# Latent attention: another order of ScalarE's copies and exponentials, and of VectorE's low parts and reciprocals

### Which function is being tuned?

```python
q_a = hidden_states @ q_a_w.T
q = rmsnorm(q_a, q_a_ln_w) @ q_b_w.T              # 16 heads of 128 + 64 (rotary)
ckv_full = hidden_states @ kv_a_w.T               # 64 latent + 64 rotary
kv = rmsnorm(ckv, kv_a_ln_w) @ kv_b_w.T
...
scores = jnp.einsum('bhqd,bhkd->bhqk', query, key_s) * SCALE
scores = jnp.where(causal[None, None], scores, -jnp.inf)
probs = jax.nn.softmax(scores.astype(jnp.float32), axis=-1)
attn = jnp.einsum('bhqk,bhkd->bhqd', probs, v)
return attn.transpose(0, 2, 1, 3).reshape(B, S, H * VD) @ o_w.T
```

### What was edited?

In ScalarE's step the copies of context and probabilities come ahead of the exponentials, and the context's ahead of the probabilities'. In VectorE's step the reciprocals come after both low parts. No instruction is added, dropped or resized, and every wait stays with its instruction.

```diff
@@ VectorE, in each step
                     if 0 <= step - 4 < U and step % 2:
                         add_out((step - 4) // 2)
-                    if 0 <= step - 1 < U:
-                        invert(step - 1)
                     if 0 <= step - 2 < U:
                         probs_lo(step - 2)
                     if 0 <= step - 3 < U:
                         context_lo(step - 3)
+                    if 0 <= step - 1 < U:
+                        invert(step - 1)
@@ ScalarE, in each step
                     if 0 <= step + LEAD - 3 < NAUX:
                         queries_hi(step + LEAD - 3)
+                    if 0 <= step - 3 < U:
+                        context_hi(step - 3)
+                    if 0 <= step - 2 < U:
+                        probs_hi(step - 2)
                     if 0 <= step - 1 < U:
                         exp(step - 1)
-                    if 0 <= step - 2 < U:
-                        probs_hi(step - 2)
-                    if 0 <= step - 3 < U:
-                        context_hi(step - 3)
```

### What does the profiler show before the change?

How to read it: one execution, slowest core, us unless ns; L and a number is a source line. 1 busy time by engine, 2 the same in 40 slices (tenths; PEclk the granted TensorE clock), 3 DMA queues, 4 the chain that set the end, 5 groups by cost and what they waited for, 6 DMA issues and landing times. The chain is left out here.

```text
span 689.6 us, 13182 instructions
## 1 busy us (share of the span) xinstructions
PE 583.2 (85%) x3766; PEld 517.7 (75%) x3766; DVE 497.3 (72%) x1549; ACT 446.5 (65%) x1240; POOL 360.7 (52%) x309
## 2 busy tenths in 40 slices
PE   3676799999999997489979897889948998889896
PEld 3655688888888887368868776678845897789886
DVE  5665878778768776487546544998755655899996
ACT  2625688787888888495545553633233863899995
POOL 0305245464655552044657756555347786775753
PEclk9868999999999999799999999999989999999999
DMA  9133223322342013145754773110108990034000
GB/s 296 69 137 126 66 93 89 135 77 93 102 129 89 28 28 146 53 147 168 237 192 156 278 253 108 39 30 24 32 1 272 121 154 19 1 47 63 17 17 17
DMA packets 45878, 71.56 MB, mean 104 GB/s; under 512 B 4336, under 2 KB 34928, under 8 KB 45296
## 3 DMA queue, kind: packets, MB, share of 16 engines
q1 hardware_dynamic: 44272, 66.53, 33.7%
q0 software_dynamic: 1536, 4.20, 1.9%
HBM read 51.04 MB, written 15.47 MB: 96 GB/s over the span
## 5 line engine op out<-in xcount | busy, mean ns | idle before, releaser
L1295 POOL TENSOR_TENSOR rw2l<-raw,rw2h 128x1024 fp32r<-128x1024 f32 x23 | 57.0, 2478 | 80.4 <-ACT rw2h L1214 80.4
L1856 POOL TENSOR_TENSOR pn<-ex,rs 128x384 f32<-128x384 f32 x64 | 52.8, 827 | 37.9 <-DVE rs L1791 37.8
L873 POOL TENSOR_TENSOR qt<-qt,bt 64x512 f32<-64x512 f32 x32 | 41.3, 1290 | 53.0 <-DMA bt<-st 51.6
L876 POOL TENSOR_TENSOR ql<-qt,qh 128x512 fp32r<-128x512 f32 x32 | 41.1, 1286 | 48.3 <-ACT qh L823 48.3
L184 PE MATMUL o_ps<-wvh,cxh 128*128 128x256 f32 x128 | 40.6, 318 | 21.0 <-DVE cxl L707 20.8
L1214 ACT CAST rw2h<-raw 128x1024 fp32r<-128x1024 f32 x23 | 24.2, 1050 | 36.6 <-PE rd_ps L186 24.7
L184 PEld LDWEIGHTS o_ps<-wvh,cxh 128*128 128x128 f32 x128 | 24.2, 189 | 29.6 <-DVE cxl L707 29.6
L712 DVE TENSOR_TENSOR ptl<-t_ps,pth 128x384 fp32r<-128x384 f32 x64 | 35.6, 557 | 11.7 <-ACT pth L788 9.8
L1741 ACT ACTIVATE ex<-sm,nm 128x256 f32<-128x256 f32 x64 | 33.0, 516 | 11.2 <-DVE nm L1786 10.8
L1679 PE MATMUL t_ps<-ident,pn 128*128 128x128 f32 x192 | 32.8, 280 | 8.9 <-DVE ptl L1796 8.0
L772 ACT ACTIVATE sm<-sm,least 128x128 f32<-128x128 f32 x64 | 25.7, 401 | 20.8 <-DVE least L688 20.4
(11 more groups left out here) (334 smaller groups left out, 2491.6 us busy)
## 6 DMA issues: line engine op xcount, KB each, us to landing
raw<-in_w SPq DMA_DIRECT2D x23, 512.0 KB, 3.8
raw<-in_w SPq DMA_DIRECT2D x8, 1024.0 KB, 5.1
pk<-in_pairs SPq DMA_DIRECT2D x8, 832.0 KB, 4.7
bt<-st SPq DMA_DIRECT2D x64, 64.0 KB, 2.0
qs<-heads SPq DMA_DIRECT2D x6, 512.0 KB, 16.7
kz<-heads SPq DMA_DIRECT2D x24, 128.0 KB, 11.3
expert_rows<-zero SPq DMA_DIRECT2D x1, 2944.0 KB, 15.4
xg<-expert_rows SPq DMA_DIRECT2D x23, 128.0 KB, 2.9
```

The source lines that it names most:

```text
L873: nc.gpsimd.tensor_add(qt[a % 2][rows, :], qt[a % 2][rows, :], bt[b % 2][rows, :]).then_inc(q_added, 1)
L876: nc.gpsimd.tensor_sub(ql[p % 2][:, j, c * CH:(c + 1) * CH], qt[a % 2][:], qh[p % 2][:, j, c * CH:(c + 1) * CH]).then_inc(q_lo, 1)
L1295: nc.gpsimd.tensor_sub(w2l[i % 3][:], raw2[i % 3][:], w2h[i % 2][:]).then_inc(w2_lo, 1)
L1856: nc.gpsimd.tensor_mul(pn[u % 3][:].rearrange("p (i c) -> p i c", c=P), ex[u % 4][:, 0:LIVE].rearrange("p (i c) -> p i c", c=P), rs[u % 4] ...
```

### How fast was the old version?

| | |
|---|---|
| median of three runs | 692.32 us (690.33 to 695.11) |
| profiled execution, its own time | 691.36 us |
| its span | 689.6 us |
| TensorE (PE) busy over the span | 583.2 us (85%) |
| VectorE (DVE) busy | 497.3 us (72%) |
| ScalarE (ACT) busy | 446.5 us (65%) |
| GpSimd (POOL) busy | 360.7 us (52%) |
| mean granted TensorE clock | 0.956 of full |

### What was predicted before the run?

A serial loop across TensorE, ScalarE and VectorE was taken to bound latent attention: 4.13 us less 0.3, about 3.8 us a step against 3.40; 64 steps add about 26 us, giving 718 us, range 704 to 736.

### Faster or slower?

The kernel now needs 4.2% more time.

| | before | after |
|---|---|---|
| median time | 692.12 us (690.33 to 695.11, 4 runs) | 721.0 us (718.81 to 725.24, 4 runs) |
| ratio to before, 95% interval | | 1.0416 (1.0368 to 1.0464) |
| profiled execution, its time and span | 691.36 us, 689.6 us | 718.81 us, 717.0 us |
| one step of the latent attention | 214.2 / 63 = 3.40 us | 241.9 / 63 = 3.84 us |
| mean granted TensorE clock | 0.956 | 0.946 |

The account below looks back on a forecast made before the run.

Parts of the forecast that it names:

- a serial loop through TensorE, ScalarE and VectorE: Latent attention: turn, context product, both copies, exponentials, reciprocal, normalisation, next turn run serially; step grows from 3.40 to 3.8 us.
- turn to the end of the context product: Loop term on TensorE, from turn start to the end of the last context product: 0.95 us.
- the two copies: Loop term on ScalarE, context copy and probability copy: 0.37 and 0.46, together 0.83 us.
- exponentials to reciprocal: Loop term from ScalarE's first exponential to VectorE's reciprocal: 1.18 us.
- reciprocal to the end of the normalisation: Loop term from VectorE's reciprocal to the end of ScalarE's normalisation: 1.17 us.
- the deduction: 0.3 us off the loop's 4.13 us, for other work inside the bounds and ScalarE instructions overlapping by about 0.1 us.
- the output product's wait for the low context: TensorE's visible wait in latent attention, 9.3 us over 44 or so steps, which the change can shorten.
- The strongest way to the other side: TensorE stays ahead, only the shortened low-context wait counts: 0.21 us a step, 13.5 us, 679 us; faster by over 1%: 0.06.
- the rest fits beside the loop: Latent attention: TensorE's other work and VectorE's rotary multiplications fit beside the loop of about 3.8 us.
- no other stage gives anything back: Outside latent attention: nothing in other stages gives back the about 26 us that its 64 steps add.

### Why was the prediction right?

The change made the kernel 4.2% slower, 692.12 to 721.0 us, and the forecast was 718 us in 704 to 736.

**Main cause.** The prediction named a serial loop through TensorE, ScalarE and VectorE, and that is what the runs showed. In the changed order ScalarE's exponentials stand behind its context copy, the copy behind TensorE's context product, the product behind the turn (transpose) of the probabilities, the turn behind the normalisation, and the normalisation behind the previous exponentials. Engines that worked beside each other (the exponentials of one unit during the turn and the context product of others) now take turns. Shown by the run that kept both new orders and only put the context product ahead of the turn: 696.23 us, against 721.0 with the loop closed and 691 without the change. The step of the pipeline, one head of one sequence, fell from 3.84 to 3.49 us; it is 3.40 us without the change.

**The loop's length.** The prediction added 4.13 us from rows of before, took off 0.3 for overlap, and said 3.8; the mean step was 3.84, and one step followed through the trace 3.77. The terms were: turn to the end of the context product 0.95, measured 1.05 to the copy's start; the two copies 0.83, measured 0.63, as each starts about 0.1 us before the one ahead of it shows its end; exponentials to reciprocal 1.18, measured 1.03, since the row of before held VectorE's addition to the residual; reciprocal to the end of the normalisation 1.17, measured 1.00, since the row of before held a copy on ScalarE. The four measured terms add up to 3.71 us, against 3.83 after the deduction; the handover of 0.06 us to the next turn, which was left out, brings them to 3.77. The reasons given for the deduction were the right ones, but its size was a round figure: 0.36 us would have been due, and that 0.3 came so near is in part luck. The Trainium skill explains the overlap ("Perfetto Trace Analysis", DVE / Act Engine Instruction): a reported end is the write's acknowledgement, while the next instruction may begin its prefetch once the one ahead has finished executing. The trace agrees: the context copy lasts from 157.06 to 157.43 and the probability copy starts at 157.32.

**VectorE's half of the change.** This was passed over, and it is the weak step. The prediction gave it no price. Alone it cost 9 us (700.01 us), because the normalisation waits for a reciprocal behind two low parts; ScalarE's half alone cost 91 us (781.66 us), because the low parts then waited behind the exponentials, and a longer chain through the output product closed; some 20 of these 91 us go beyond what its full-clock step of 4.50 us accounts for, and part of them was spent at a lower granted clock. Together they cost 29 us: VectorE's order takes back most of what ScalarE's alone would lose. The forecast hit because the loop was laid out with both in place, and because the low parts just fit beside the exponentials: in the step followed through the trace the last low part ends at the very moment at which the reciprocal starts, 158.72 us, and by the overlap of VectorE's instructions some 0.08 us were to spare. That was not foreseen.

**That the output product's wait for the low context could shrink.** By the waits on the whole stage it grew, from 18.8 to 29.5 us, since the low parts wait for copies that themselves wait. The strongest way to the other side, 679 us, rested on it. But it was not what bounds the changed kernel: with the whole change and the low context made ahead of the low probabilities, the wait fell to 8.7 us and the kernel took 722.23 us, as without that swap.

**That the rest fits beside the loop, and that no other stage gives anything back.** The second held: the stretch between the first and last probability copies grew by 27.7 us, the span by 27.4. The first held for the work that was named, TensorE's other products and VectorE's rotary multiplications: 56 of 63 steps are 3.76 or 3.77 us long. It did not hold for a copy of expert weights on ScalarE (1.04 us, four times), which stands in the loop and makes four steps 4.36 us long; such longer steps are why the mean is 3.84 and not 3.77. In the middle of the stage the clock had no part in it: the granted clock between 110 and 260 us was 1.00 (2.4 GHz) in both kernels.

### What carries over to other kernels?

In a software pipeline over engines that keep program order, write the chain of "stands behind" for every engine as a loop from one step to the next, and add up its durations, less what the instructions overlap (here 4.13 us by rows of before, 3.77 in the end); if the sum passes the present mean step, expect the reordering to lose, however full the engines look. A step of nearly constant length where it used to vary is the sign of such a loop. A copy that is moved ahead of other work holds that work up unless what it reads is ready by then: moving its producer ahead as well (here the context product) is what opens the loop again. Two reorderings on different engines are not two effects to be added: here +91 (part of it at a lower clock) and +9 us gave +29.

### What did the runs show of the hardware?

The probability copy, 384 columns out of PSUM, has a median of 458 ns where it follows the exponentials (kernel before, and with VectorE's order alone) and 485, 485, 486 and 481 ns in the four kernels where it follows the context copy. The same instruction thus reports a length that goes with ScalarE's order; 27 ns times 64 is 1.7 us. No run tells whether the instruction ahead of it or what other engines do meanwhile makes the difference, nor whether the engine was really longer at it or the reported start merely shifted.
